# A scale from the smaller of root and inverse maximum, scales back in two GpSimd operations, and another order

## The diff under test

Three things change.

1. The rounding scale. Before: `floor = 1/root`, `dx = max(am, floor)/127`, `qs = 1/dx`. After: `inv = 1/am`, a step of its own, and `qs = min(inv, root) * 127`.
2. The scale back. Before: for `o`, `m`, `u` one POOL operation, `dx * root * step`; for `a` one DVE operation. After: for all four, two POOL operations, `max(am * root, 1)` and then `* step`, from the maximum and the root alone, with 1/127 now in `step`. The three activations of the recurrence wait for POOL's in place of DVE's.
3. `ORDER`. The tokens of the second batch load first. The steps stand in another order in many places; the steps of `keep`, which only keep TensorE busy, number 12 in place of 10, with 31 matmuls in all both times.

```diff
-load_x:0 load_cond0a load_cond0b load_g0 load_qkv load_g1 norm_mm0 ada_c load_cond1 ln1_moments:0 load_x:1 load_p2 ada0_z
-load_w1 ln1_rstd:0 ln1_norm:0 norm_mm1 norm_rows0 ada0_T norm_rows1 ada0_s ada0_r cond_mm0a ada0_B cond_mm0b ada0_q abs_wa0
...
-norm_rows3 probT:1 g1:0 ada5_s abs_a11 ada5_r ln2_rstd:1 abs_a10 g2:0 up3:0 abs_a6 abs_a3 x2:1 g3:0 ada5_B round_r2 sum4 ada5_q
-load_wm2 load_wm1 down0:0 mean4 ln2_moments:1 round_r0 abs_wi round_r1 t1 t2 ln2_norm:1 t0 round_r3 down1:0 m0 m1 m2 abs_wf
...
+load_x:1 load_x:0 load_cond0a load_cond0b load_g0 load_qkv norm_mm0 ada_c ada0_z load_g1 load_cond1 load_p2 ln1_moments:0
+ln1_rstd:0 norm_mm1 norm_rows0 ln1_norm:0 scale_bq ada0_T norm_rows1 ada0_s ada0_r cond_mm0a cond_mm0b abs_wa1 cond_rows0 ada0_B
+xn1T:0 abs_wa0 cond_T0 sum0 hT:0 cond_gate cond_f0 mean0 round_wa1 q_mm:0 k_mm:0 v1_mm:0 round_wa0 ln1_moments:1 load_p1 load_p0
+rows0_copy load_w1 qT:0 abs_wa2 tern_wa0 ada0_q ada0_mm v0_mm:0 kT:0 ada0_y abs_wa3 ada1_z v1:0 ada1_T tern_wa1 v0:0 s_mm:0
...
+xb:1 abs_a3 cond_f1 qT:1 abs_a1 ln2_norm:0 load_g2 ada2_y v1_mm:1 xn2T:0 kT:1 ada3_z v1:1 abs_a2 ada3_T tern_wa3 h2T:0 s_mm:1
...
+ada5_T g2:0 up3:0 g3:0 ada5_s ada5_r x2:1 ln2_rstd:1 load_wm2 ada5_B sum4 load_wm1 ada5_q norm_rows2 round_r0 down0:0 mean4
...
-        SCALES_USED = {"a": (("sg_ready", 1), ("th_ready", 1), ("z3q_ready", 3)), "o": (("to_ready", 1),),
+        SCALES_USED = {"a": (("sg_ready", 1), ("th_ready", 1), ("si_ready", 1)), "o": (("to_ready", 1),),
                        "m": (("sgm_ready", 2), ("u_ready", 3)), "u": (("t2_ready", 1),)}
...
-        DQ_ORDER = in_order("dq_", [f"{k}:{i}" for k in "omu" for i in range(UNITS)])
+        ROUNDED = {"a": (("z3q_ready", 3),), "o": (("zoq_ready", 1),), "m": (("zmq_ready", 1),), "u": (("uq_ready", 1),)}
+
+        DQ_ORDER = in_order("dq_", [f"{k}:{i}" for k in "aomu" for i in range(UNITS)])
...
             if b.i >= 0:
-                eng.wait_ge(s["dq_made"], DQ_ORDER.index(f"{k}:{b.i}") + 1)
+                eng.wait_ge(s["dq_made"], 2 * DQ_ORDER.index(f"{k}:{b.i}") + 2)
...
                 wait(pool, s[f"q{k}_ss"], b)
-                if k == "a":
-                    wait(pool, s["qa_steps"], b.back(2), 3, 3)
-                else:
-                    wait(pool, s[f"q{k}_steps"], b.back(2), 1, 2)
+                wait(pool, s[f"q{k}_steps"], b.back(2), 2, 2)
                 gp.tensor_tensor(q["r"][:, col], q["ss"][:, col], neg_half[:, 0:1], ALU.pow).then_inc(ready, 1)
...
-            def scale_back(k, column_):
+            def scale_back(k, step):
...
                     if b.i == 0:
-                        pool.wait_ge(s["wmean_ifg_ready"], 2)
-                    wait(pool, s[f"q{k}_steps"], b, 1, 2)
-                    gp.tensor_scalar(q["dq"][:, b.p, :], q["dx"][:, b.p, :], q["r"][:, b.p:b.p + 1], wstep[:, column_:column_ + 1],
-                                     ALU.mult, ALU.mult).then_inc(s["dq_made"], 1)
+                        pool.wait_ge(s["wmean_ifg_ready"], 1 if k == "a" else 2)
+                    wait(pool, s[f"q{k}_am"], b, *((3, 3) if k == "a" else (1, 1)))
+                    wait(pool, s[f"q{k}_r"], b)
+                    made = 2 * DQ_ORDER.index(f"{k}:{b.i}") + 1
+                    gp.tensor_scalar(q["dq"][:, b.p, :], q["am"][:, b.p, :], q["r"][:, b.p:b.p + 1], 1.0, ALU.mult,
+                                     ALU.max).then_inc(s["dq_made"], 1)
+                    pool.wait_ge(s["dq_made"], made)
+                    gp.tensor_tensor(q["dq"][:, b.p, :], q["dq"][:, b.p, :], step, ALU.mult).then_inc(s["dq_made"], 1)
                 return part
...
                     wait(act, s[mm], b)
-                    wait(act, s["qa_steps"], b, 3, 3)
+                    dq_of(act, b, "a")
                     for name in free:
...
                 wait(dve, s[f"q{k}_steps"], b.back(2), 1, 2)
+                dq_of(dve, b.back(2), k)
                 ve.tensor_reduce(QN[k]["am"][:, b.p, j:j + 1], z[b.p], AX.X, ALU.max,
...
-            floors = [0]
-
-            def scales(b, k, J, step=None):
-
-                q, steps_, p = QN[k], s[f"q{k}_steps"], b.p
-                root, floor = q["r"][:, p:p + 1], q["floor"][:, p:p + 1]
-                wait(dve, s[f"q{k}_r"], b)
-                floors[0] += 1
-                made = floors[0]
-                ve.reciprocal(floor, root).then_inc(s["floors"], 1)
-                wait(dve, s[f"q{k}_am"], b, J, J)
-
-                if J > 1:
-                    for name, n in SCALES_USED[k]:
+            def inverse(k, J):
+
+                def part(b):
+                    wait(dve, s[f"q{k}_am"], b, J, J)
+                    wait(dve, s[f"q{k}_steps"], b.back(2), 2, 2)
+                    ve.reciprocal(QN[k]["inv"][:, b.p, :], QN[k]["am"][:, b.p, :]).then_inc(s[f"q{k}_steps"], 1)
+                return part
+
+            def scales(k):
+
+                def part(b):
+                    q, p = QN[k], b.p
+                    wait(dve, s[f"q{k}_r"], b)
+                    wait(dve, s[f"q{k}_steps"], b, 1, 2)
+                    for name, n in ROUNDED[k]:
                         wait(dve, s[name], b.back(2), n, n)
-                else:
                     dq_of(dve, b.back(2), k)
-                dve.wait_ge(s["floors"], made)
-                dx, qs, dq = (q[n][:, p, :] for n in ("dx", "qs", "dq"))
-                ve.tensor_scalar(dx, q["am"][:, p, :], floor, 1.0 / 127.0, ALU.max, ALU.mult).then_inc(steps_, 1)
-                wait(dve, steps_, b, 1, 2 if J == 1 else 3)
-                ve.reciprocal(qs, dx).then_inc(steps_, 1)
-                if J > 1:
-                    if b.i == 0:
-                        dve.wait_ge(s["wmean_ifg_ready"], 1)
-                    ve.scalar_tensor_tensor(out=dq, in0=dx, scalar=root, in1=wmean_ifg[:, :],
-                                            op0=ALU.mult, op1=ALU.mult).then_inc(steps_, 1)
+                    ve.tensor_scalar(q["qs"][:, p, :], q["inv"][:, p, :], q["r"][:, p:p + 1], 127.0, ALU.min,
+                                     ALU.mult).then_inc(s[f"q{k}_steps"], 1)
+                return part
...
-            KEPT_BUSY = (4, 5, 1, 7, 1, 2, 1, 4, 5, 1)
-            BEFORE_Y = (0,)
+            KEPT_BUSY = (1, 1, 1, 4, 5, 7, 1, 2, 1, 3, 4, 1)
+            BEFORE_Y = (0, 1, 2, 3)
```

More of the change, by code:

```diff
@@ L16 @@
 ORDER = """
-load_x:0 load_cond0a load_cond0b load_g0 load_qkv load_g1 norm_mm0 ada_c load_cond1 ln1_moments:0 load_x:1 load_p2 ada0_z
-load_w1 ln1_rstd:0 ln1_norm:0 norm_mm1 norm_rows0 ada0_T norm_rows1 ada0_s ada0_r cond_mm0a ada0_B cond_mm0b ada0_q abs_wa0
-abs_wa1 scale_bq cond_rows0 cond_T0 xn1T:0 cond_gate cond_f0 hT:0 sum0 mean0 round_wa0 round_wa1 q_mm:0 tern_wa0 load_p0 ada0_y
-ada0_mm v1_mm:0 load_p1 qT:0 abs_wa2 ada1_z rows0_copy ada1_T k_mm:0 v0_mm:0 v1:0 ada1_s ada1_r xb:0 abs_wa3 kT:0 tern_wa1
@@ L21 @@
[L21 to L24, removed]
@@ L25 @@
-abs_a1 ada3_B qT:1 v1_mm:1 ada3_q xn2T:0 abs_a2 ada3_mm v1:1 ada3_y s_mm:1 h2T:0 ada4_z abs_a8 ada4_T up0:0 v0_mm:1 score_max:1
-ada4_s nbias:1 ada4_r ada4_y ada5_z exp:1 g0:0 v0:1 ada5_T up1:0 probT_mm:1 abs_a9 row_sums:1 abs_a7 abs_a0 up2:0 av_mm:1
-norm_rows3 probT:1 g1:0 ada5_s abs_a11 ada5_r ln2_rstd:1 abs_a10 g2:0 up3:0 abs_a6 abs_a3 x2:1 g3:0 ada5_B round_r2 sum4 ada5_q
-load_wm2 load_wm1 down0:0 mean4 ln2_moments:1 round_r0 abs_wi round_r1 t1 t2 ln2_norm:1 t0 round_r3 down1:0 m0 m1 m2 abs_wf
@@ L29 @@
[L29 to L52, removed]
@@ L53 @@
-int_u0:2 keep7 qT_u0:2 qT_u1:2 am_u:3 int_u1:2 x5:2 quant_u:3 keep8 y_mm:2 gate_u:2 round_u:3 int_u0:3 qT_u0:3 int_u1:3 qT_u1:3
-dq_u:3 x5:3 store:2 keep9 y_mm:3 gate_u:3 store:3
+load_x:1 load_x:0 load_cond0a load_cond0b load_g0 load_qkv norm_mm0 ada_c ada0_z load_g1 load_cond1 load_p2 ln1_moments:0
+ln1_rstd:0 norm_mm1 norm_rows0 ln1_norm:0 scale_bq ada0_T norm_rows1 ada0_s ada0_r cond_mm0a cond_mm0b abs_wa1 cond_rows0 ada0_B
+xn1T:0 abs_wa0 cond_T0 sum0 hT:0 cond_gate cond_f0 mean0 round_wa1 q_mm:0 k_mm:0 v1_mm:0 round_wa0 ln1_moments:1 load_p1 load_p0
@@ new lines @@
+rows0_copy load_w1 qT:0 abs_wa2 tern_wa0 ada0_q ada0_mm v0_mm:0 kT:0 ada0_y abs_wa3 ada1_z v1:0 ada1_T tern_wa1 v0:0 s_mm:0
+ada1_s ada1_r ada1_B cond_mm1 probT_mm:0 score_max:0 ln1_rstd:1 ada1_q ln1_norm:1 nbias:0 ada1_up xb:0 exp:0 abs_a4 ada1_mm sum1
+av_mm:0 load_p4 load_a7 probT:0 load_p5 load_a6 mean1 load_w2 row_sums:0 round_wa2 ada1_gate cond_rows1 ada1_y ada2_z x2:0
+ada2_T cond_T1 tern_wa2 xn1T:1 ada2_s ada2_r hT:1 abs_a5 ln2_moments:0 ada2_B q_mm:1 ada2_q k_mm:1 ada2_mm ln2_rstd:0 round_wa3
@@ new lines @@
+xb:1 abs_a3 cond_f1 qT:1 abs_a1 ln2_norm:0 load_g2 ada2_y v1_mm:1 xn2T:0 kT:1 ada3_z v1:1 abs_a2 ada3_T tern_wa3 h2T:0 s_mm:1
+ada3_s ada3_r abs_a8 ada3_B norm_mm2 v0_mm:1 score_max:1 up0:0 ada3_mm ada3_q nbias:1 exp:1 g0:0 g1:0 up1:0 abs_a7 probT:1
+ada3_y row_sums:1 v0:1 ada4_z abs_a0 probT_mm:1 ada4_T up2:0 av_mm:1 abs_a9 ada4_s ada4_r abs_a10 abs_a11 ada4_y ada5_z abs_a6
```

(50 more changed lines are left out.)

8 lines of the change are left out of this document (4 added, 4 removed).

## The program it belongs to

```python
def _act_quant(x):
    scale = 127.0 / jnp.clip(jnp.max(jnp.abs(x), axis=-1, keepdims=True), 1e-05)
    return jnp.clip(jnp.round(x * scale), -128, 127) / scale
def _weight_quant(w):
    scale = 1.0 / jnp.clip(jnp.mean(jnp.abs(w)), 1e-05)
    return jnp.clip(jnp.round(w * scale), -1, 1) / scale
def _bitlinear(x, w, nw, b=None):
    xn = x * jax.lax.rsqrt(jnp.mean(jnp.square(x), axis=-1, keepdims=True) + 1e-08) * nw
    ...
def _forward(x, c, ...):
    ...
    mx = _layernorm(x) * (1 + sc_msa[:, None, :]) + s_msa[:, None, :]
    i = _bitlinear(mx, wi, ni)
    f = jax.nn.sigmoid(_bitlinear(mx, wf, nf))
    i = jax.nn.silu(i) * (1 - f)
    o = _hgrn_scan(i, f)
    g = _bitlinear(mx, wg, ng)
    o = _rmsnorm(o, gn, 1e-05) * jax.nn.silu(g)
    x = x + g_msa[:, None, :] * _bitlinear(o, wo, no_)
    mlp_in = _layernorm(x) * (1 + sc_mlp[:, None, :]) + s_mlp[:, None, :]
    return x + g_mlp[:, None, :] * _hgrn_mlp(mlp_in, wm1, nm1, wm2, nm2)
```

## Baseline

| | before |
|---|---|
| time, median of 3 (lowest to highest) | 168.8 us (168.63 to 170.0) |
| the profiled execution: its time, its span | 168.78 us, 167.0 us |
| spans of the 8 cores | 162.7 to 167.0 us |
| busy PE, DVE, ACT, POOL | 79%, 72%, 67%, 46% of the span |
| chain that ended last | PE 27%, DMA 18%, DVE 18%, POOL 17%, issue 13% |

### Its profile

One profiled execution on the slowest core, in us unless ns is written; L12 is line 12 of the kernel. 1 busy time (PEld: TensorE's weight loads), 2 busy tenths in 40 slices (PEclk: granted clock), 3 DMA queues, 4 the chain that ended last, 5 costly groups with the idle time before them and its releaser, 6 DMA issues.

```text
span 167.0 us, 2754 instructions; the slowest of 8 cores (162.7 to 167.0 us)
## 1 busy us (share of the span) xinstructions
...
## 2 busy tenths in 40 slices
PE   4979499989999899899776999864489667766751
...
DVE  0311469975675569999999896889888998769841
ACT  2320322942779989889869699869789996266840
POOL 3340000420864322066377300399977988865521
PEclk9999956999977999999997899999558999999999
DMA  3899999999999999789700000000000000000001
GB/s 55 205 320 342 344 355 296 349 307 352 340 327 333 358 311 334 256 221 273 288 4 0 4 0 0 4 0 4 0 0 0 0 4 31 2 31 0 2 15 48
DMA packets 5274, 25.53 MB, mean 153 GB/s; under 512 B 646, under 2 KB 1158, under 8 KB 3852
## 3 DMA queue, kind: packets, MB, share of 16 engines
...
HBM read 24.84 MB, written 0.52 MB: 152 GB/s over the span
## 4 chain that ended last, share of the span: by engine, by line
PE 27%; DMA 18%; DVE 18%; POOL 17%; issue 13%; ACT 3%; SPq 2%; POOLq 1%; DVEq 0%; ACTq 0%
DMA arena<-wa_dram 9%; DMA arena<-wm_dram 9%; PE bank L1598 4%; PE bank L1587 4%; PE bank L1512 4%; DVE absum L1277 4%; PE bank L1754 3%; POOL wqkv L656 3%; DVE qu_am L1000 2%; POOL ada_fl_b L569 1%; PE bank L1497 1%; POOL arena L604 1%; POOL ln_rstd L579 1%; POOL ada_r_b L566 1%; PE bank L1788 1%
## 5 line engine op out<-in xcount | busy, mean ns | idle before, releaser
L719 ACT ACTIVATE tern_wm<-arena 128x1536 bf16<-128x1536 f32 (+5 forms) x17 | 25.0, 1471 | 11.0 <-DMA arena<-wa_dram 8.3
L564 POOL TENSOR_SCALAR ada_ve_b<-ada_ss_b 128x2 f32<-128x2 f32 x6 | 1.1, 191 | 39.1 <-DVE ada_ss_b L1371 39.1
L1587 PE MATMUL bank<-arena,w 128*128 128x256 f32 x64 | 16.6, 412 | 1.3 <-ACT arena L771 0.9
L1598 PE MATMUL bank<-arena,w 128*128 128x256 f32 x64 | 14.5, 383 | 0.5 <-ACT arena L818 0.4
L1587 PEld LDWEIGHTS bank<-arena,w 128*128 128x128 f32 x64 | 12.9, 208 | 3.3 <-ACT arena L771 0.9
L1754 PE MATMUL bank<-arena,feat 128*2 128x512 f32 (+1 forms) x32 | 12.2, 534 | 1.0 <-DMA arena<-Wc_dram 1.0
L1598 PEld LDWEIGHTS bank<-arena,w 128*128 128x128 f32 x64 | 11.9, 190 | 2.1 <-DMA w<-W_dram 0.5
L1684 PE MATMUL bank<-tern_wm,arena 128*128 128x512 bf16 x32 | 9.8, 407 | 3.8 <-ACT arena L905 1.6
L1277 DVE TENSOR_REDUCE absum<-arena 128x1 f32<-128x1536 f32 (+1 forms) x5 | 10.7, 2165 | 2.2 <-DMA arena<-wa_dram 2.2
L1778 PE MATMUL bank<-row_source,ident 6*128 6x512 f32 x12 | 9.4, 928 | 2.4 <-DMA row_source<-rows_dram 2.4
L1312 DVE TENSOR_SCALAR arena<-arena,winv 128x1536 int16<-128x1536 f32 (+3 forms) x10 | 11.2, 1140 | 0.0
...
## 6 DMA issues: line engine op xcount, KB each, us to landing
...
```

What stands on the lines that cost most here:

```text
L719: sc.activation(weight_junk[:, 2 * H * C - size:2 * H * C], x, ACT.Abs, accum_out=absum[:, j:j + 1]).then_inc(s["absum_act"], 1)
L1587: last = te.matmul(bank[3 - q % 2][:, m * S:(m + 1) * S], w1[:, k, (2 * q + m) * P:(2 * q + m + 1) * P], h2T[:, k, :], start=k == 0, stop= ...
L1598: last = te.matmul(bank[3][:, c * S:(c + 1) * S], w2[:, k, c * P:(c + 1) * P], g[:, k, :], start=k == 0, stop=k == HC - 1)
```

## Expected

Loads filling the DMA queues until about 85 us, then a token-unit pipeline with POOL and DVE busy, were taken as the limits. 168.8 less 0.8 (tail), 0.2 (middle) and 0.9 (front) gave 166.9 us, range 163.8 to 170.2 us.

## Measured

New time over old: 1.0158, so slower.

| | before | after |
|---|---|---|
| time, median of 4 (lowest to highest) | 169.33 us (168.63 to 170.0) | 172.19 us (171.84 to 172.62) |
| the profiled execution: its time, its span | 168.78 us, 167.0 us | 172.09 us, 170.3 us |
| busy PE, DVE, ACT, POOL | 132.7, 121.0, 111.2, 77.5 us | 141.2, 116.3, 114.6, 80.2 us |

The changed kernel takes 1.0158 times the time of before, with a 95% interval of 1.0100 to 1.0216: it is slower.

A forecast was written before the change was run, and what follows sets the result against it.

The forecast's parts named there:

- The front: Up to about 85 us: column sum moved ahead of the attention sum gains 1.7 us, the tokens lose 0.8 us.
- The tokens: At the start: loading the second batch's tokens first (262 KB) delays all else by about 0.8 us.
- The scales on VectorE: In the quantisations: only one scalar operation stays behind the root, so DVE is some 3.3 us less busy.
- The middle: Token units before the last 20 us: 1 us gained on DVE, 0.8 us lost on POOL.
- The tail: Last 20 us: scales follow two roots (unit 2's m, unit 3's u) at once, 0.4 us saved at each, 0.8 us.
- The strongest way to the other side: From 107 to 140 us POOL, not DVE, sets the pace; nine scale backs cost 3 us more, giving about 171 us.

## Review

### Why the prediction was wrong

It said 166.9 us, 1.9 us faster, with a range of 163.8 to 170.2; 172.19 us was measured beside 169.33. The main cause is that the new order delays the first block: its first residual sum ends 1.8 us later and its second 2.2 us later in the median of the cores. The second cause is the added GpSimd operation of each scale back, worth 1.6 us in the new order. With both taken back the kernel took 0.9947 times the time of before (0.9892 to 1.0002), beside 1.0158 with the whole change; with only the order up to the first residual sum put back it took 1.0070 times, with only the GpSimd operation put back 1.0146.

- *The front: 1.7 us gained by the column sum that moves ahead of the second attention sum, 0.8 us lost by the tokens, 0.9 us gained in all.* This is the step that failed, in its sign. The column sum did move, but VectorE was not the only one that held the attention sum. In the median of the cores the sum started 0.96 us behind its product in place of 1.43, so 0.5 us was won in place of 1.7, and the product itself ended 0.5 us later (67.85 in place of 67.32 us; 69.7 in place of 67.7 on core 3). The sum ended at 69.9 us in place of 69.6. The prediction priced one move on one engine in a list that reorders five. Further on, the new list puts a spread of norm rows and a piece of the small network ahead of the last product of the first batch on TensorE: from the GELU that this product reads to the residual sum it is 2.5 to 2.7 us, in place of 2.0 in before and 2.0 with the tokens alone moved. A part of this is the lower clock told of below: with the new front in the old kernel it is 2.2 to 2.3 us on four cores and 2.7 on the four whose clock fell before 80 us.
- *The tokens: 0.8 us.* Right in direction, and under-sized: with this step alone moved in the old kernel the first modulated tokens came 1.0 us later in the median of the cores, the first up projection 1.2 us later, and the kernel took 1.0069 times the time (1.0008 to 1.0129). With the whole change the first up projection came 1.4 us later, so most of what is lost up to there stands already with the tokens.
- *The scales on VectorE: 3.3 us less busy.* The mechanism held: one reciprocal and one scalar operation of 159 and 210 ns, VectorE 4.7 us less busy over the span. With the old front and one GpSimd operation, the stretch from the second residual sum of the first block to the last sum of the kernel took 57.8 to 58.1 us on six of eight cores, where before took 58.8, so about 1 us is gained. The order of the units brings nothing by itself: with the old scales in the new order the stretch took 60.6 to 60.8 us on the cores with the higher clock.
- *The middle: 1 us gained on VectorE, 0.8 us lost on GpSimd.* The second term is mis-sized by half, and the balance came out the wrong way. GpSimd was already 84% busy from 120 to 140 us; the change took it to 95%. On an engine so full the twelve added operations of 0.19 us, with their semaphores (0.58 us in place of 0.34 us for each scale back, 2.9 us for twelve), count for more than half: taking them away shortened the stretch from 60.2 to 58.7 us in the median (1.6 us before rounding) and the kernel from 175.48 to 173.14 us on one chip. This price is that of the new order. With the old order the changed scales, both operations included, left the kernel where it was: 1.0032 times the time of before (0.9984 to 1.0081).
- *The tail: 0.8 us gained at two roots.* Mis-sized: 0.45 us. For the last unit's widest scale the maximum ended last, not the root (158.9 against 158.4 us before), so the gain is that of the two operations behind the maximum: from the end of the maximum to the end of the scale 0.95 us before and 0.70 after. At the other root, that of the third unit's `m`, it is 0.96 us before and 0.76 after from the end of the root to the end of the scale. From the second unit's last sum to that of the fourth it is 0.7 us less (18.5 beside 19.2 us), and a part of that is the order, with which alone it is 18.7 us.
- *The strongest way to the other side: GpSimd sets the pace, 171 us.* The mechanism was right, and it is the smaller of the two causes. Its 171 us leaves the front at nothing (168.8 + 3 - 0.8), and the front was the larger loss.

TensorE's granted clock took part. On seven of eight cores it fell to 0.5 (the 1.2 GHz level of 2.4) between 80 and 90 us; before, two cores fell, between 85 and 95 us. How busy TensorE had been does not tell the two apart: on core 3 it was busy for 18.96 of the 20 us up to 80 us after the change, and for 19.53 before. From the first residual sum to the second the one core whose clock stayed near full needed 22.2 us, the seven others 23.1 to 23.9. In before, cores that kept it needed 22.6 us and the two that didn't 24.9 and 25.6. So without the fall the new order would be 0.4 us quicker in that stretch, and it hands that back. The fall comes with the new front: on one chip the old kernel with that front had a mean clock of 0.60 to 0.71 from 80 to 90 us on seven cores, and the kernels with the old front and with the tokens alone had 0.96 to 1.00 on all eight. What in the front brings it is not shown; with two GELU steps of the changed kernel moved ahead of column sums no core was below 0.81 there. Behind the second residual sum the clock counts as well: three cores with a mean of 0.83 up to the last sum of the second unit, and full behind it, needed 59.6 to 59.8 us, the five with 0.76 and 0.91 needed 60.5 to 60.6, and two cores of before with 0.83 and 1.0 needed 58.7 and 59.0. Of the 1.7 us lost in that stretch, 0.7 to 0.8 thus goes with the clock.

Open: what divides the rest of the 1.8 us of the first residual sum. At that sum the tokens alone account for 0.2 to 0.4 us beside the kernel with the old front on their own chip, and for 1.0 us beside the trace of before, which was taken apart. The spreads of norm rows and the value product were not moved by themselves. Moving two GELU steps ahead of the column sums brought nothing at the down projection (72.3 to 74.4 us, beside 72.6 to 73.7), because a sum over partitions on TensorE still stood ahead of it and waited for the last column sum.
